# Preparing the second stage inside the first, and loading a third stage's data ahead of its weights

**Profiler page.** The page is one execution under the profiler, slowest core; times in us unless marked ns, Lnnn a source line. Parts: engine busy times, 40 slices in busy tenths (PEclk is TensorE's granted clock), DMA queues, the critical chain, the costliest instruction groups (busy, mean ns, idle before and its releaser), DMA issues. The chain is left out here.

```text
span 6844.3 us, 128548 instructions
## 1 busy us (share of the span) xinstructions
PE 6033.9 (88%) x48057; PEld 4327.1 (63%) x48057; DVE 5830.6 (85%) x4437; ACT 5875.1 (86%) x5994; POOL 143.6 (2%) x217
## 2 busy tenths in 40 slices
PE   7499999999999999999999999999999999935555
PEld 4366666666666666666666666666666666624554
DVE  5299889998899889988998899889988888858886
ACT  1199999999999999999999999999999999932222
POOL 0000000000000000000000000000000000000110
PEclk9799999999999999999999999999999999967777
DMA  7422212221222112211221122112221111122220
GB/s 267 163 70 77 61 48 63 80 63 46 61 78 71 46 55 77 77 48 47 79 80 46 49 73 79 55 46 69 79 61 47 47 46 47 46 65 58 59 59 21
DMA packets 469581, 463.10 MB, mean 68 GB/s; under 512 B 163637, under 2 KB 351957, under 8 KB 467865
## 3 DMA queue, kind: packets, MB, share of 16 engines
q1 hardware_dynamic: 463512, 448.56, 21.6%
q0 software_dynamic: 5376, 5.30, 0.3%
HBM read 291.45 MB, written 162.14 MB: 66 GB/s over the span
## 5 line engine op out<-in xcount | busy, mean ns | idle before, releaser
L659 ACT ACTIVATE a_wave<-a_ps_turn 128x1024 f32<-128x1024 f32 x5120 | 4901.9, 1355 | 66.5 <-PE a_ps_turn L593 66.1
L593 PE MATMUL a_ps_turn<-a_q_r,a_k_r 64*128 64x512 f32 x20480 | 3382.7, 397 | 357.7 <-ACT a_wave L659 278.7
L676 DVE SCALAR_TENSOR_TENSOR a_weight<-a_wave,a_head_c,a_weight 128x2048 f32<-128x2048 f32 x1536 | 3613.1, 2352 | 81.2 <-DVE a_weight L676 0.5
L593 PE MATMUL a_ps_turn<-a_q_r,a_rounder 64*128 64x512 f32 x20480 | 3237.0, 391 | 5.0 <-issue 5.0
L593 PEld LDWEIGHTS a_ps_turn<-a_q_r,a_k_r 64*128 64x128 f32 x20480 | 1950.8, 184 | 1503.7 <-ACT a_wave L659 824.0
L593 PEld LDWEIGHTS a_ps_turn<-a_q_r,a_rounder 64*128 64x128 f32 x20480 | 1978.2, 185 | 242.4 <-issue 9.0
L676 DVE SCALAR_TENSOR_TENSOR a_weight<-a_wave,a_head_c 128x2048 f32<-128x2048 f32 x512 | 1203.4, 2350 | 558.6 <-ACT a_wave L659 558.6
L653 ACT ACTIVATE a_weight<-a_weight,a_head_c 128x2048 f32<-128x2048 f32 x512 | 1177.5, 2300 | 36.2 <-issue 30.9
L613 PE MATMUL a_ps_out<-a_weight,a_v_r 128*32 128x512 f32 x4096 | 546.3, 605 | 8.4 <-ACT a_weight L653 6.8
L613 PEld LDWEIGHTS a_ps_out<-a_weight,a_v_r 128*32 128x32 f32 x4096 | 80.6, 108 | 195.0 <-issue 184.4
L572 POOL COPY a_head_c<-a_table 128x5 f32 (+1 forms) x128 | 52.6, 411 | 5622.1 <-ACT a_weight L653 5622.0
(11 more groups left out here) (238 smaller groups left out, 2019.7 us busy)
## 6 DMA issues: line engine op xcount, KB each, us to landing
a_q_r<-qs_d SPq DMA_DIRECT2D x256, 320.0 KB
qs_d<-a_q_hl SPq DMA_DIRECT2D x224, 320.0 KB, 5.1
a_k_r<-k_d SPq DMA_DIRECT2D x512, 128.0 KB
a_q_r<-qs_d SPq DMA_DIRECT2D x256, 160.0 KB
k_d<-p_k_hl SPq DMA_DIRECT2D x8, 4096.0 KB, 12.8
a_k_r<-k_d SPq DMA_DIRECT2D x512, 64.0 KB
o_d<-a_out SPq DMA_DIRECT2D x512, 34.0 KB
num<-o_d SPq DMA_DIRECT2D x32, 512.0 KB
```

Of the source, the lines that this page charges most:

```text
L593: last = nc.tensor.matmul(ps_turn[slot_of(r, s, f)][:, half, :], exact(w(rows[half])), exact(q_r[rows[half], k, f, :]), start=(i == 0), st ...
L659: nc.scalar.activation(wave[:, s // 2 % 2, f, s % 2, :], ps_turn[slot_of(r, s, f)][:].rearrange("p a b -> p (a b)"), ACT.Sin, scale=TURN_I ...
L676: return v.scalar_tensor_tensor(both(weight[:, i, :, :]), both(wave[:, i % 2, f, :, :]), head_c[:, k, f:f + 1], to, ALU.mult, ALU.add)
```

**Starting point.**

| what | value |
|---|---|
| time, median of 3 runs | 6848.12 us (6847.32 to 6848.30) |
| profiled execution, its time | 6846.15 us |
| profiled execution, its span | 6844.3 us |
| ScalarE busy | 5875.1 us (86%) |
| TensorE busy | 6033.9 us (88%) |
| VectorE busy | 5830.6 us (85%) |
| projection, first to last VectorE operation | 1.15 to 258.8 us |
| attention, first sine to the last copy out of PSUM | 335.64 to 6045.8 us |
| routed block, first DMA issue to the end | 6054.3 to 6844.3 us |

**Task.**

```python
q = (x @ Wq.T + bq)...; k = (x @ Wk.T + bk)...; v = (x @ Wv.T + bv)...
sim = einsum('bhid,bhjd->bhij', q, k) / sqrt(hd) / (abs(temperature)[0] + 0.1)
for fi, freq in enumerate([31., 37., 41., 43., 47.]):
    scores = scores + alpha[:, fi] * sin(2*pi * sim / freq + phi[:, fi])
w = sigmoid(scores);  w = w / (sum(w, -1) + 1e-10)
x = layernorm(x + layernorm(w @ v @ Wo.T + bo) * gamma + beta)
# then a routed block: 127 of 1024 tokens of a batch are picked by a router, go through
# attention and an MLP, and are put back among the others
x = layernorm(x + ffn(x))
```

**Modification.**

- The attention's tiles for q, k, v, the rounding constants, the head tables and the rates, with their semaphores, are allocated in a `Shared` object that lives over both stages.
- GpSimd's clearing of these tiles, the 24 small loads of constant rows (16 before), the table loads, the phase rows (half as long) and ScalarE's table warm-up are put into the projection.
- The loads of head 0 are issued between the stores of batch 6 and batch 7.
- SyncE no longer waits at the end of the projection for its stores. SyncE and ScalarE wait for them at the start of the attention (`all_kept`).
- The routed block issues the loads of batch 0's data first, then the small constants, then the six weight loads, which have a semaphore of their own that TensorE waits for ahead of its first use.

```diff
+class Shared:
+        self.q_r = sb("a_q_r", [P, 2, NF, HALF])
+        self.k_r = sb("a_k_r", [P, 2, 2, L])
+        self.v_r = sb("a_v_r", [P, 2, LT, VP])
...
+    def all_kept(self, eng):
+        eng.wait_ge(self.whole_kept, 16 * (B + 1))
+        eng.wait_ge(self.k_kept, 16 * (B + 1))
+        eng.wait_ge(self.v_kept, 16 * (B + 1))
+        eng.wait_ge(self.tot_kept, 16)
...
 # project_qkv, SyncE
+                sp.dma_start(sh.table[:],
+                             tab_d[:, 0, :].partition_broadcast(P)).then_inc(sh.table_in, 16)
...
                 for b in range(2):
                     sp.wait_ge(x_turned, b + 2)
                     load(b + 2, b)
                     keep(b, b == 0)
+                    if b == 0:
+                        sp.wait_ge(phase_step, 2)
+                        sp.dma_start(ph_d.rearrange("i h f l -> (h f) i l"), phase_rows[:]).then_inc(phase_kept, 16)
+                sp.wait_ge(cleared, 10)
+                for j in range(2):
+                    at = 64 * j + ONE_ROW
+                    for i in range(2):
+                        sp.dma_start(rounder[at:at + 1, i, :], fixed_r[:, i, :]).then_inc(sh.fixed_in, 16)
+                    for k in range(2):
+                        for i in range(2):
+                            for row in range(2):
+                                sp.dma_start(k_r[64 * j + 48 + row:64 * j + 49 + row, k, i, :].rearrange("p (a l) -> p a l", a=2),
+                                             fixed[:, i:i + 1, :].broadcast_to([1, 2, HALF])).then_inc(sh.fixed_in, 16)
+                        sp.dma_start(q_r[at:at + 1, k, :, :], fixed[:, 0:1, :].broadcast_to([1, NF, HALF])).then_inc(sh.fixed_in, 16)
                 with sp.Fori(1, B // 2 - 1, 1) as pair:
...
                 keep(B - 2)
+
+                sp.wait_ge(phase_kept, 16)
+                for f in range(NF):
+                    sp.wait_ge(q_kept[f], 16 * (KC + 1))
+                sp.wait_ge(k_kept, 16 * 2)
+                sp.wait_ge(v_kept, 16 * 2)
+                sh.load_qk(sp, 0, 0, 0, 0, qs_d, k_d, ph_d)
+                sh.load_v(sp, 0, 0, 0, v_d)
                 keep(B - 1)
                 sp.wait_ge(tot_ready, 1)
                 sp.dma_start(vs_d[:, :, :], v_tot[:]).then_inc(tot_kept, 16)
-                for f in range(NF):
-                    sp.wait_ge(q_kept[f], 16 * (KC + 1))
-                sp.wait_ge(whole_kept, 16 * (B + 1))
-                sp.wait_ge(k_kept, 16 * (B + 1))
-                sp.wait_ge(v_kept, 16 * B + 16)
-                sp.wait_ge(tot_kept, 16)
...
 # oscillatory_attention
-                load(0, 0)
+                sh.all_kept(sp)
...
-                pe.wait_ge(cleared, 9)
-                pe.wait_ge(fixed_in, 16 * 16)
+                pe.wait_ge(fixed_in, 16 * 24)
                 pe.wait_ge(qk_loaded[0], LOADS)
...
-                act.wait_ge(setup, 1)
-                nc.scalar.activation(warm[:, 1:2], warm[:, 0:1], ACT.Silu)
+                sh.all_kept(act)
...
 # routed_block
                 sp.sem_inc(S["dense_stored"], 16)
                 fetch(0)
                 load(woa_in[:], wo_a.rearrange("(m p) i -> p m i", p=P))
...
+                    load_w(wqkv[:, :, n * D:(n + 1) * D], w.rearrange("(c p) n -> p c n", p=P))
+                load_w(wo_sb[:], wo.rearrange("(c p) n -> p c n", p=P))
+                load_w(w1_sb[:], w1.rearrange("(c p) n -> p c n", p=P))
+                load_w(w2_sb[:], w2.rearrange("(c p) n -> p c n", p=P))
...
                         ready("hn_drawn")
+                        pe.wait_ge(weights_in, 16 * WEIGHT_LOADS)
```

More of the change, by code:

```diff
@@ L74, in wait_pos, with __init__, load_qk, load_v @@
         eng.wait_ge(sem, value)
-def project_qkv(nc, x, wq, bq, wk, bk, wv, bv, temperature, alpha, phi, q_d, qs_d, k_d, v_d, vs_d, tab_d):
+class Shared:
+    def __init__(self, nc, ctx):
+        sb = lambda n, shape: ctx.enter_context(nc.sbuf_tensor(n, shape, FP32))
+        sem = lambda n: ctx.enter_context(nc.semaphore(n))
+        self.q_r = sb("a_q_r", [P, 2, NF, HALF])
+        self.k_r = sb("a_k_r", [P, 2, 2, L])
+        self.v_r = sb("a_v_r", [P, 2, LT, VP])
+        self.rounder = sb("a_rounder", [P, 2, P])
+        self.table = sb("a_table", [P, H, NF])
+        self.rate = sb("a_rate", [P, KC, NF])
+        self.head_c = sb("a_head_c", [P, 2, NF])
+        self.warm = sb("a_warm", [P, 2])
+        self.qk_loaded = [sem("qk_loaded0"), sem("qk_loaded1")]
+        self.v_loaded = [sem("v_loaded0"), sem("v_loaded1")]
+        self.table_in, self.rate_in, self.fixed_in = sem("table_in"), sem("a_rate_in"), sem("a_fixed_in")
+        self.cleared, self.const_ready = sem("a_cleared"), sem("const_ready")
+        self.whole_kept, self.k_kept, self.v_kept, self.tot_kept = sem("whole_kept"), sem("k_kept"), sem("v_kept"), sem("tot_kept")
+    def all_kept(self, eng):
[3 more added lines that the diff above has]
+        eng.wait_ge(self.tot_kept, 16)
+    def load_qk(self, sp, g, k, b, j, qs_d, k_d, ph_d):
+        q_r, k_r = self.q_r, self.k_r
+        halved = lambda half: slice(half * HALF, (half + 1) * HALF)
+        to_q = lambda row, count, src: sp.dma_start(q_r[row:row + count, k, :, :], src).then_inc(self.qk_loaded[k], 16)
+        to_k = lambda row, count, i, src: sp.dma_start(k_r[row:row + count, k, i, :], src).then_inc(self.qk_loaded[k], 16)
+        dims = slice(j * HD, (j + 1) * HD)
+        for n in range(2):
+            for i in range(2):
+                to_k(64 * n, 2 * HD, i, k_d[b, 2 * i:2 * i + 2, dims, :])
+                to_k(64 * n + 2 * HD, HD, i, k_d[b, 2 * i, dims, :])
+            to_q(64 * n, 2 * HD, qs_d[b, 0:1, dims, :, halved(n)].broadcast_to([2, HD, NF, HALF]))
+            to_q(64 * n + 2 * HD, HD, qs_d[b, 1, dims, :, halved(n)])
+            to_q(64 * n + 3 * HD, 2, ph_d[:, j:j + 1, :, :].rearrange("i o f l -> i (o f) l"))
+    def load_v(self, sp, k, b, j, v_d):
+        sp.dma_start(self.v_r[:, k, :, 0:HD], v_d[b, :, :, j * HD:(j + 1) * HD]).then_inc(self.v_loaded[k], 16)
@@ L79, in project_qkv @@
+def project_qkv(nc, sh, x, wq, bq, wk, bk, wv, bv, temperature, alpha, phi, q_d, qs_d, k_d, v_d, vs_d, tab_d, ph_d):
     with ExitStack() as ctx:
@@ L89, in project_qkv @@
         tab_w = sb("p_tab_w", [H, 8, NF])
-        rate = sb("p_rate", [P, KC, NF])
+        rate, whole_kept, k_kept, v_kept, tot_kept = sh.rate, sh.whole_kept, sh.k_kept, sh.v_kept, sh.tot_kept
+        q_r, k_r, v_r, rounder, rate_in, cleared = sh.q_r, sh.k_r, sh.v_r, sh.rounder, sh.rate_in, sh.cleared
+        phase = sb("p_phase", [H * NF, 2])
+        phase_rows = sb("p_phase_rows", [H * NF, 2, HALF])
+        fixed = sb("p_fixed", [1, 2, HALF])
+        fixed_r = sb("p_fixed_r", [1, 2, P])
+        phase_step, phase_kept = sem("phase_step"), sem("phase_kept")
         x_in = sb("p_x_in", [P, 2, LT, D])
@@ L108, in project_qkv @@
         q_kept = [sem(f"q_kept{f}") for f in range(NF)]
-        whole_kept, k_kept, v_kept = sem("whole_kept"), sem("k_kept"), sem("v_kept")
         q_step, q_split, k_step, k_split = sem("q_step"), sem("q_split"), sem("k_step"), sem("k_split")
-        tab_in, tab_step, tab_done, tab_kept, rate_in = sem("tab_in"), sem("tab_step"), sem("tab_done"), sem("tab_kept"), sem("rate_in")
-        totals, tot_ready, tot_kept = sem("totals"), sem("tot_ready"), sem("tot_kept")
+        tab_in, tab_step, tab_done, tab_kept = sem("tab_in"), sem("tab_step"), sem("tab_done"), sem("tab_kept")
+        totals, tot_ready = sem("totals"), sem("tot_ready")
         with nc.Block() as block:
@@ L157, in _ @@
                     sp.dma_start(rate[:, m, :], tab_d[8 * m:8 * m + 8, 1, :].unsqueeze(1).broadcast_to([8, HD, NF])).then_inc(rate_in, 16)
+                sp.dma_start(sh.table[:],
+                             tab_d[:, 0, :].partition_broadcast(P)).then_inc(sh.table_in, 16)
+                for i in range(2):
+                    sp.dma_start(phase[:, i:i + 1], tab_d[:, 2 + i, :].rearrange("h (f o) -> h f o", o=1),
+                                 allow_slow_non_contiguous=True).then_inc(sh.table_in, 16)
                 for b in range(2):
@@ L184, in _ @@
                                         pattern=[[-1, P]], channel_multiplier=1).then_inc(ident_done, 1)
+                nc.gpsimd.memset(q_r[:].rearrange("p a f l -> p (a f l)"), 0.0).then_inc(cleared, 1)
+                nc.gpsimd.memset(k_r[:].rearrange("p a i l -> p (a i l)"), 0.0).then_inc(cleared, 1)
+                nc.gpsimd.memset(v_r[:].rearrange("p a b c -> p (a b c)"), 0.0).then_inc(cleared, 1)
+                nc.gpsimd.memset(rounder[:].rearrange("p i k -> p (i k)"), 0.0).then_inc(cleared, 1)
+                nc.gpsimd.memset(sh.warm[:], 0.0).then_inc(cleared, 1)
+                for i, value in enumerate((ROUND, -ROUND)):
+                    last = nc.gpsimd.memset(fixed_r[:, i, :], value)
+                last.then_inc(cleared, 1)
+                nc.gpsimd.memset(fixed[:, 0, :], 1.0).then_inc(cleared, 1)
```

(59 more changed lines are left out.)

**Predicted.** The prediction took two waits for transfers, before the attention and at the routed block's start, to bound what could be saved: 6848 - 60 - 12 + 3 = 6779 us, 8 times in 10 between 6765 and 6797.

**Effect.** The edit saved 0.69% of the run time.

The changed kernel takes 6801.97 us (median of 4 runs, 6793.15 to 6806.16) where the kernel before takes 6848.21 (4 runs): ratio 0.9931, 95% interval 0.9914 to 0.9948, 46 us less. The forecast was 6779, with 6765 to 6797 as its range: the direction held, the gain came out a third too small, and the time lies 5 us above the range. The profiled execution took 6802.64 us, with a span of 6800.9 us (43.4 us less than before).

The account below looks back on a forecast made before the run.

Parts of the forecast that it names:

- 60 us off the wait between projection and attention: Between projection and attention: first sine at 276 us in place of 335.6, which takes off 60 us.
- 12 off the start of the routed block: Routed block's start: with batch 0's data loaded first, the first operation on den comes at 6080, 12 us earlier.
- 3 paid in the projection: Projection: two small VectorE copies of phase rows and 24 more issues on SyncE cost an estimated 3 us.
- both stretches: Between projection and attention, and at the routed block's start: compute engines idle for transfers, so time removed comes off the end.
- ScalarE's wait for batch 7's stores would end last: Between projection and attention: batch 7's stores land last, at 271 us as before if undelayed; head 0's loads by 262.
- the heads keep their pace: Attention: the heads after head 0 were claimed to run at the same pace as before the change.
- the head's loads share queue and issuing engine with these stores, so I add 5 us: Between projection and attention: head 0's loads delay batch 7's stores by 5 us, from 271 to a first sine at 276.

**Why the prediction was right in direction and too large in size.**

The forecast was 6779 us: 60 us off the wait between projection and attention, 12 off the start of the routed block, 3 paid in the projection. Measured were 6802. All three terms were mis-sized.

**The main cause of the gain** is that the attention's preparation and its first head's loads no longer stand between the two stages: from VectorE's last operation of the projection to the first sine 76.8 us passed before (258.8 to 335.6), and 28.9 after (264.4 to 293.3). With the routed block put back in its old order, this part alone took the kernel to 6809.4 us, 37.7 below the kernel before; its first sine stood at 294.1.

**Right:** that both stretches were waits for transfers on the only path; that ScalarE's wait for batch 7's stores would end last (the first sine waited for the store of the totals); that the heads keep their pace (first sine to last copy out of PSUM 5709.5 us before, 5710.8 after).

**Wrong, the largest miss: "the head's loads share queue and issuing engine with these stores, so I add 5 us".** The mechanism was named, and mis-sized. I took the loads to be over in time because they had taken 32.7 us in the kernel before, and did not ask what SyncE could not do meanwhile. It had stood 22.0 us in their 15 issues even there, and in the changed kernel it was bound to them for 30.7 us, so batch 7's q, v and k, ready at 244.7, 258.4 and 264.1 us, were issued at 268.0, 273.9 and 274.6. Before, q and v had landed while VectorE still worked on k, and 4 MB were left at the end; now all 6 MB came after the last operation, at 406 GB/s. Between VectorE's end and the first sine the forecast had 17 us (258.8 to 276), 12 for the stores as before and 5 for the sharing; it took 28.9, so the sharing cost 17 and not 5. With half of the loads issued one batch earlier the same stretch is 15.7 us, the first sine comes 11.8 us sooner, and the launch took 6789 us. With ScalarE issuing the loads the stores went out on time, but the loads took 34 us to issue all the same, the store of k took 21.6 us to land beside them (11.7 alone, in the kernel before), and the first sine came 3 us later than in the change. ScalarE also began them 14 us later (251.7 against 237.3), so what another engine alone does is not shown; that starting them earlier helps is. How much of the 17 us is the bound engine and how much the DMA engines that loads and stores share stays open; both follow from the loads standing where they stood.

**Wrong: "I estimate 3 us" for what the projection pays.** I looked at the two copies and 24 issues that it got, and left out GpSimd's clearing as free, since GpSimd had been idle. Started at 1.5 us, it held one VectorE operation of 5 columns for 6.80 us (0.22 before), and everything behind it; the stage ended 5.6 us late. (In the other traces with this clearing the stage ended at 265.6 to 266.8 us, 1 to 2 us later than here, so the cost may be nearer 7.) With the clearing put behind VectorE's weight copy, one wait more, the operation took 0.22 us again and the first sine came 5.6 us earlier. The Trainium skill, page "SBUF — State Buffer", section "Who interferes with whom", says that GpSimd and VectorE share a pair of ports under an exclusive lock, which a `tensor_scalar` can need, and that the one that comes second waits. The trace agrees in kind. It shows more than one instruction's wait: the operation began at 3.28 us, the first clearing was over at 5.85, and it ended at 10.08, when the next three were over too.

**Wrong: the 12 us in the routed block.** I had the first operation on `den` 26 us after the block's start, in place of 37.8: 18 us for batch 0's data, 6 for the small constants behind it, 2 of setup. It came after 38.8. The issue of the first constant stood for 11.86 us behind batch 0's data, and the last one went out 24 us after the block's start and landed 8 us later, 32.1 us after it. Then the setup took 6.7 us, since one cast in it took 4.55 us (0.23 before) beside a GpSimd addition that now began at the same time. In the profiled pair the new order did bring 3.2 us up to the end of the first reciprocal (43.5 to 40.4), and they come from that same clash: before, it had fallen on the second operation on `den`, 4.40 us, which now took 0.23. In three more traces with the new order the first operation on `den` came after 34.9 to 37.4 us and the reciprocal ended after 36.4 to 38.9, so the order is worth 3 to 7 us in all. With the constants ahead of the data the first operation on `den` came after 28.3 us and the reciprocal was over after 34.0; that median was no lower than that of the change, so the effect is seen in the trace alone.

**Do the pieces close?** Of the forecast's 69 us the profiled pair shows 43.4: 42.3 at the first sine (57 forecast, with the projection's 3), 3.2 in the routed block (12 forecast), less 1.3 in the attention and 0.8 after the reciprocal, which are as large as the scatter between traces. With the three edits together, clearing later, loads spread, constants first, the launch took 6780.1 us (6775.8 to 6784.0), 69.9 below the kernel before on the same chip. What was missing lay in these three places. That kernel is not the one forecast: that its time lies near 6779 says where the missing time was, not that the sum was right. By the instants of the change, the 23 us that the forecast was off split into some 12 between VectorE's end and the first sine, 3 in the projection and 9 in the routed block. The first two are known to 1 or 2 us, the third to about 4.

**What to carry to other kernels.**

Work moved into an earlier stage is free only if the engine, the queue and the ports it needs there are idle at that moment: read what the issuing engine has to send next, and when that is ready, before putting a long run of loads ahead of it. Place such loads where the queue is idle for as long as they take, here one batch earlier, rather than at the last place where their data allow it. And give loads that every engine waits for their place ahead of the large ones: behind 3 MB the last of them was issued 24 us into the block, ahead of them 4.4 us.

**What the runs showed of the hardware that was not expected.**

- **A GpSimd operation can hold a VectorE operation until it is over.** 6.78 to 6.80 us in place of 0.22 for 5 columns, in every kernel that clears from 1.5 us on. Not every operation is held: the two before it, also beside the clearing, took 0.15 us each, 0.15 and 0.14 in the kernel before. The effect is there in the kernel before, too: the operation on `den` took 4.40 us beside GpSimd's addition of 4.59 us, and 0.23 in the change, where the addition ran beside another operation, a cast, which then took 4.55.
- **An engine that issues a DMA can stand in it.** 0.4 to 0.5 us is usual; 10.10 to 11.86 us behind batch 0's data (about 3 MB) in the four traces with the new order. A pair of q loads took 3.93 us as the first pair of a head on an idle queue (kernel before), 8.92 and 8.96 as the second pair, behind the same head's other loads, and 10.79 as the first pair soon after a 4 MB store. That a full queue holds the issuing engine is inferred from what stood ahead each time; what is seen is that nothing behind such an issue goes out.
- **The head's loads use few DMA engines.** In the kernel before, where no store was under way, head 0's 1.8 MB took 22.0 us to issue, and TensorE waited for them until 32.7 us after the first issue. The windows view of the kernel before, in the middle of them:

```profile
313.00:321.00 8.00, 0.00 (x0) 0.00 (x0) 0.00 (x0) 0.00 (x0) 0.00 (x0) 0.50 0.15 56
```

  A share of 0.15 is 2.4 engines of 16, at 56 GB/s, where stores of 128 partitions reach 406. The Trainium skill, page "DMA: Bandwidth & Descriptors", section "Why a DMA increments its semaphore by 16 and not by 1", says that a DMA runs on the largest number of engines, up to 16, that divides the slowest dimension of both sides. The share agrees in kind: 8 of the 15 loads, with two thirds of the bytes, have 2 there on the side they read (two parts of k, two copies of q, two phase rows), so by that rule they run on two engines. No run here gave them another shape.
